# One-hots of a graph network's layers: one ScalarE instruction a tile that writes bytes, and a mask copy moved behind the sum

### What is the reference?

```python
w = jax.nn.relu(edge_attr @ Wn + bn).reshape(E, 16, 16)
msg = jnp.einsum('ei,eio->eo', x[src], w)
sums = jax.ops.segment_sum(msg, dst, num_segments=n_nodes)
cnt = jax.ops.segment_sum(jnp.ones((E,)), dst, num_segments=n_nodes)
aggr = sums / jnp.maximum(cnt, 1.0)[:, None]
return aggr + x @ Wr + b
```

### What does the change do?

In the layers ScalarE makes all eight one-hots, with one instruction a tile: 1/sqrt(|8 (iota - hi) + 2^-12|), which is 64 where they match and at most 0.36 elsewhere, written as an 8-bit integer into the high byte of each bf16 element (64 there is the bf16 value 2.0); the low bytes are cleared once. The counts and sums are thus doubled, and the factor that divides by the counts takes that in. VectorE's one-hot in the layers goes, and its copy of the scatter mask comes behind the sum. The first pass keeps its way.

```diff
-FIRST_ACT_TILE = (2, 1)
+FIRST_ACT_TILE = 2
+STEP, AT_MATCH = 8.0, 2.0 ** -12
+MATCHED = 2.0
...
+        high_byte = onehot[:].bitcast(mybir.dt.uint8).rearrange("p b t (n two) -> p b t n two", two=2)[:, :, :, :, 1]
...
-                link(nc.vector.tensor_scalar(neg_hi[:], hi_f[:], -1.0, None, ALU.mult))
+                link(nc.vector.tensor_scalar(neg_hi[:], hi_f[:], -step, at_match, ALU.mult, ALU.add))
...
                 if ahead:
                     mask_src(g + 1, u + b, 1 - b)
-                one_hots(g, local, b, range(FIRST_ACT_TILE[1]))
+                reduce_group(g, b, S["hi_part"], F)
                 place_mask(g, local, b, 1)
-                reduce_group(g, b, S["hi_part"], F)
                 split_message(g, b, msg, S["red_done"], upto(g, 1, 1))
...
-            split_hi("dst")
-            dve.sem_inc(S["hi_dst_ready"], 1)
+            split_hi("dst", STEP, AT_MATCH)
+            nc.vector.memset(onehot[:], 0.0).then_inc(S["hi_dst_ready"], 1)
...
-                    nc.vector.tensor_scalar(rc_t[:], w_ps[1][:, 0:HI], float(F), 1.0, ALU.mult, ALU.max).then_inc(S["rc_chain"], 1)
+                    nc.vector.tensor_scalar(rc_t[:], w_ps[1][:, 0:HI], float(F), MATCHED, ALU.mult, ALU.max).then_inc(S["rc_chain"], 1)
...
             act.wait_ge(S["hi_dst_ready"], 1)
+            nc.scalar.preload_act_table(ACT.Abs_reciprocal_sqrt)
+
+            def matches(g, local, b):
+
+                act.wait_ge(S["oh_act"], upto(g, 1, 0))
+                act.wait_ge(S["scat_done"], upto(g, 1, 0) - 1)
+                for t in range(G):
+                    ins = nc.scalar.activation(high_byte[:, b, t], iota[:], ACT.Abs_reciprocal_sqrt, scale=STEP,
+                                               bias=neg_hi[:, bass.ds(local * G + t, 1)])
+                ins.then_inc(S["oh_act"], 1)
...
-                one_hots(g, local, b, FIRST_ACT_TILE[1])
+                matches(g, local, b)
...
+            nc.scalar.preload_act_table(ACT.Sqrt)
             layer_norm()
...
             def scatter(g, local, b, k, end=False):
-                pe.wait_ge(S["oh_dve"], upto(g, 1, 1))
+                if k == 0:
+                    pe.wait_ge(S["oh_dve"], upto(g, 1, 1))
```

More of the change, by code:

```diff
@@ L140, in gnn_kernel @@
         whi, wmid, wlow = (w_split[:, n * LAYERS * FF:(n + 1) * LAYERS * FF] for n in range(3))
-        dist = sb("dist", [P, G, HI], bf16)
+        dist = sb("dist", [P, G - FIRST_ACT_TILE, HI], bf16)
+        high_byte = onehot[:].bitcast(mybir.dt.uint8).rearrange("p b t (n two) -> p b t n two", two=2)[:, :, :, :, 1]
         x0_t = sb("x0_t", [P, HI])
@@ L399, in mask_x, with split_hi @@
                     in1=w_ps[0][:, b * 512:b * 512 + N_FETCH[b] * P].rearrange("p (t e) -> p t e", e=P), op0=ALU.is_equal, op1=ALU.mult).then_inc(S["x_mask_done"], 1)
-            def split_hi(k):
+            def split_hi(k, step, at_match):
                 link(nc.vector.tensor_scalar(tmp_i[:], idx[k][:, 0:TILES], 3, None, ALU.arith_shift_right))
                 link(nc.vector.tensor_copy(hi_f[:], tmp_i[:]))
-                link(nc.vector.tensor_scalar(neg_hi[:], hi_f[:], -1.0, None, ALU.mult))
+                link(nc.vector.tensor_scalar(neg_hi[:], hi_f[:], -step, at_match, ALU.mult, ALU.add))
             dve.wait_ge(S["idx_src_in"], 16)
-            split_hi("src")
+            split_hi("src", 1.0, 0.0)
             dve.wait_ge(S["idx_dst_in"], 16)
@@ L548, in first_group @@
                     low_part(g - 1, 1 - b)
-                one_hots(g, g, b, range(FIRST_ACT_TILE[0]))
+                one_hots(g, g, b, range(FIRST_ACT_TILE))
                 if behind:
@@ L742, in between @@
                         nc.scalar.activation(ym[:], ys[:], ACT.Copy).then_inc(S["y_mid"], 1)
-                one_hots(g, g, b, FIRST_ACT_TILE[0], between)
+                one_hots(g, g, b, FIRST_ACT_TILE, between)
                 silu(g, b)
```

### What did one profiled run look like?

The page is one execution under the profiler, slowest core; times in us unless marked ns, Lnnn a source line. Parts: engine busy times, 40 slices in busy tenths (PEclk is TensorE's granted clock), DMA queues, the critical chain, the costliest instruction groups (busy, mean ns, idle before and its releaser), DMA issues.

```text
span 3201.0 us, 72253 instructions
## 1 busy us (share of the span) xinstructions
PE 2757.9 (86%) x18947; PEld 2208.1 (69%) x18947; DVE 3015.7 (94%) x5571; ACT 2656.9 (83%) x4544; POOL 2243.9 (70%) x2359
## 2 busy tenths in 40 slices
PE   5788877888699999999978888888888888888887
PEld 3666666666477777777757777777776777777776
DVE  5999999998799999999979999999998999999998
ACT  4888888888388888888868888888887888888887
POOL 4777777776377777777747777777766777777774
PEclk7999999999799999999989999999998999999999
DMA  7554444444122222222222222222222222222221
GB/s 174 130 134 135 135 135 131 131 135 135 45 64 65 69 64 64 69 65 64 64 54 64 64 69 65 64 65 69 64 52 66 67 67 64 64 70 65 64 66 42
DMA packets 262920, 262.28 MB, mean 82 GB/s; under 512 B 60712, under 2 KB 185048, under 8 KB 262628
## 3 DMA queue, kind: packets, MB, share of 16 engines
q1 hardware_dynamic: 186836, 205.94, 21.4%
q0 software_dynamic: 75488, 54.16, 9.9%
q10 hardware_dynamic: 560, 1.81, 0.1%
HBM read 219.51 MB, written 42.15 MB: 82 GB/s over the span
## 4 chain that ended last, share of the span: by engine, by line
DVE 51%; issue 14%; DVEq 5%; ACT 2%; PE 2%; POOL 1%; DMA 0%; ACTq 0%
DVE msg L473 20%; DVE prod L438 15%; DVE spread L508 8%; DVE onehot L492 3%; DVE rest L479 2%; ACT parts L723 1%; DVE x_masked L527 1%; DVE q L498 1%; DVEq L435 1%; POOL xg L308 1%; DVEq L432 1%; PE acc L915 1%; DVEq L506 1%; DVEq L498 1%; DVEq L646 1%
## 5 line engine op out<-in xcount | busy, mean ns | idle before, releaser
L308 POOL DMA_INDIRECT xg<-node_table,idx_src x1764 | 1666.6, 945 | 711.8 <-issue 455.9
L915 PE MATMUL acc<-onehot,spread 128*128 128x392 bf16 x9408 | 1656.6, 333 | 90.1 <-DVE spread L508 89.4
L915 PEld LDWEIGHTS acc<-onehot,spread 128*128 128x128 bf16 x9408 | 1340.4, 146 | 344.4 <-DVE spread L508 100.7
L700 ACT ACTIVATE dist<-iota,neg_hi 128x392 bf16<-128x392 f16 x2646 | 1394.0, 607 | 0.0
L707 ACT ACTIVATE onehot<-dist 128x2744 bf16<-128x2744 bf16 (+1 forms) x392 | 944.6, 2410 | 33.4 <-PE acc L915 0.3
L473 DVE TENSOR_REDUCE msg<-prod 128x128 f32<-128x2048 f32 (+1 forms) x392 | 786.5, 2006 | 0.0
L508 DVE TENSOR_TENSOR spread<-q,parts 128x1024 bf16<-128x1024 bf16 x1176 | 736.9, 681 | 1.4 <-ACT parts L718 1.4
L438 DVE SCALAR_TENSOR_TENSOR prod<-w_ps,xg 128x512 f32<-128x512 f32 x1176 | 727.4, 679 | 5.5 <-DMA xg<-node_table,idx_src 5.5
L308 POOL DMA_INDIRECT yg<-y_table,idx_dst x588 | 575.2, 978 | 214.6 <-issue 175.6
L855 PE MATMUL w_ps<-w_now,ea 112*128 112x256 bf16 x2352 | 362.9, 278 | 208.1 <-DVE prod L438 208.1
L868 PE MATMUL cnt<-cols_now,tab_parts 98*128 98x256 bf16 x3528 | 441.8, 276 | 7.7 <-ACT xg L792 7.7
(11 more groups left out here) (121 smaller groups left out, 1097.6 us busy)
## 6 DMA issues: line engine op xcount, KB each, us to landing
cols_now<-one_hot_columns SPq DMA_DIRECT2D x294, 196.0 KB
ea<-edge_parts SPq DMA_DIRECT2D x294, 192.0 KB
xg<-node_table,idx_src POOLq DMA_INDIRECT x1764
lo_all<-lo_rows SPq DMA_DIRECT2D x394, 64.0 KB
one_hot_columns<-cols_new SPq DMA_DIRECT2D x50, 392.0 KB
hi_all<-hi_rows SPq DMA_DIRECT2D x50, 196.0 KB
yg<-y_table,idx_dst POOLq DMA_INDIRECT x588
edge_parts<-yh SPq DMA_DIRECT2D x147, 64.0 KB
```

What stands on the lines that cost most here:

```text
L308: pool.indirect_dma_start(out=to[:, b, t * width:(t + 1) * width], out_offset=None, in_=rows, in_offset=bass.IndirectOffsetOnAxis(ap=idx[w ...
L700: ins = nc.scalar.activation(dist[:, t - first, :], iota[:], ACT.Abs, bias=neg_hi[:, bass.ds(local * G + t, 1)])
L915: last = nc.tensor.matmul(acc[:, 0:HI], columns_of[:, :, t], onehot[:, b, t, :], start=False, stop=end and n == 2 and t == G - 1)
```

### What were the times without the change?

| what | value |
|---|---|
| time, median of 3 (lowest to highest) | 3205.87 us (3203.23 to 3209.11) |
| the profiled execution's own time | 3203.06 us |
| its span | 3201.0 us |
| VectorE (DVE) busy | 3015.7 us, 94% |
| TensorE (PE) busy | 2757.9 us, 86% |
| ScalarE (ACT) busy | 2656.9 us, 83% |
| GpSimd (POOL) busy | 2243.9 us, 70% |
| chain that ended last | DVE 51%, issue 14%, DVEq 5% |
| ScalarE `dist<-iota,neg_hi`, line 700 | x2646, 1394.0 us, mean 607 ns |
| ScalarE `onehot<-dist`, line 707 | x392, 944.6 us, mean 2410 ns |
| GpSimd gathers `xg`, line 308 | x1764, 1666.6 us, mean 945 ns |

### What was expected?

VectorE alone would need 7.45 us a group, but GpSimd's gathers hold it at 7.50 to 7.52: 0.27 x 294 = 79 us gained, about 7 us of costs against it, so 3134 us, 8 times in 10 between 3112 and 3162.

### Did it help?

The kernel now needs 2.4% less time.

With the change the kernel took 3129.64 us (median of 4, 3124.44 to 3131.39); before, on the same chip, 3207.49 us (3203.23 to 3210.15). The ratio is 0.9756, 95% interval 0.9739 to 0.9773, so it is 2.3 to 2.6% faster.

What follows compares the result with a forecast made beforehand.

Steps and rivals of the forecast that it cites:

- 0.33 us less for VectorE alone: VectorE in the layers: without its one-hot (0.23 us) and nearly all the mask copy's 0.10, a group falls to 7.45 us.
- ScalarE's room: ScalarE in the layers: eight one-hots at 0.53 us each, 4.2 us together, fit into the group.
- The rival: ScalarE: byte stores or new function take 0.9 us an instruction, about 8.5 us a group, near 3410 us; slower overall 0.07.
- GpSimd stops the gain: GpSimd's six gathers a group, about 1.25 us apart, stop the gain a little before VectorE's 7.45 us.
- its own pace: GpSimd in the layers: its six gathers by themselves take about 7.48 us a group.
- The few longer gathers: GpSimd in the layers: occasional longer gathers raise its 7.48 us a group to 7.50 to 7.52.
- The mechanism that I gave: GpSimd has no lead now, so some gathers land late; with clearing the one-hots, about 7 us.
- All three layers alike: All layers: 294 groups, each gaining the same 0.27 us, 79 us together.
- One-time costs: Against the gain: clearing the one-hots once and some gathers landing late, together about 7 us.
- The first layer: ScalarE, waiting for the scatter two groups back, has almost no slack where counting lengthens TensorE's group; should cost little.

### Why was the prediction right, and which steps of it missed?

The prediction was 3134 us: 0.27 us less in each of 294 groups, and 7 us of costs against it. Measured were 3129.64 us against 3207.49, so the kernel is 2.3 to 2.6% faster.

**The main cause is that VectorE, which sets the pace in the layers, has less to do in each group.** The forecast was 0.33 us less for VectorE alone, from 7.78 to 7.45 us, and this step held. Moving the mask copy alone behind the sum took the group from 7.783 to 7.694 us and the kernel from 3203.36 to 3178.46 us: the copy lies in the wait for the sum's end (2.31 us from sum to subtraction with and without it). The one-hot of 0.23 us is the rest: without it, and with GpSimd out of the way (five gathers a group instead of six), the group took 7.461 us in two layers. With all six gathers, as the change has them, it took 7.491, 7.489 and 7.517 us in the three layers, 0.27 to 0.29 less than before.

**ScalarE's room.** The prediction gave ScalarE's eight one-hots 0.53 us each, 4.2 together, and saw room for them: measured 4.22, with some 2.0 us of waiting ahead of them in a group of layer 2. The shorter work is worth nothing by itself: with byte one-hots for seven tiles and VectorE still making one, the kernel took 3183.07 us and the group 7.694 us, as with the mask copy alone. What I had assumed, that ScalarE could take the eighth tile only in the new form, was wrong: in the old two steps for all eight tiles the kernel took 3137.53 us. There ScalarE is full at 7.502 us a group in layer 2 and over full in layer 1 (7.648). So most of the 78 us comes from taking work off VectorE. The byte form adds about 8 us by the times (3137.53 against 3129.64), about 12 by the ratios to the kernel before on each chip (0.9793 and 0.9756). The Trainium skill, "ScalarE: Activation LUTs", section "What ACT_TABLE_LOAD costs", gives an activation with a bias per partition 280 ns + 0.833 ns an element whatever the function, which for 392 elements would be an estimate of 607 ns; the trace agrees with 607 ns for the old distance and 612 ns for the new function with its byte stores. The rival, that byte stores or the new function would take 0.9 us an instruction, fell with it.

**GpSimd stops the gain at 7.50 to 7.52 us instead of 7.45.** That it stops the gain held, and its own pace was forecast at 7.48 us; measured were 7.491 and 7.489 us in layers 1 and 2. The few longer gathers, which were to make 7.50 to 7.52 of it, did not show there: of the 970 gathers in the middle of these two layers one took over 1 us. Layer 3's 7.517 us lies in that range by luck, as shown below. The mechanism that I gave failed too. I had written that GpSimd would have no lead and that gathers which land late would cost time. VectorE waits for gathers 5.6 us in the whole run, and before 5.5. GpSimd keeps a lead: from the start of a group's last gather to the instruction behind its products (`x_masked`) stay 9.4 us in layer 1, 5.7 late in layer 2 and 7.9 in layer 3, where 10.2 were the rule before. What lengthens the group is that a gather starting just behind one small subtraction of VectorE (`parts<-rest`) lengthens it from 0.29 us to 0.33 to 0.36, in every second group of layer 1. My reading is that VectorE, whenever it runs ahead, comes to stand on that spot and is held there, at GpSimd's own 6 x 1.248 = 7.49 us. The trace fits: in layer 1 the nearest gather's start drifts towards the subtraction over the first groups and then stays within 0.04 us of it to the layer's end. With five gathers a group it went to 7.461 us, and the kernel to 3116.34 us. That GpSimd causes the 0.03 us is shown by this run; that it happens at the port to SBUF, the memory on the chip that both engines read, is argued. The Trainium skill, "SBUF — State Buffer", section "Who interferes with whom", says that a VectorE instruction with two SBUF inputs contends with a GpSimd one that reads SBUF. The trace fits that, but not a block for the other's whole length: the subtraction grew by 0.04 to 0.07 us, the gather lasted 0.94.

**All three layers alike.** The prediction counted 294 equal groups. This failed: layer 3 runs at 7.517 us, and not by GpSimd, since it takes 7.513 with five gathers too. Every second group, the one whose start follows the loop's jump back, has 0.50 us from the subtraction `rest` to the one behind it, in layer 3 of the changed kernel (timeline, VectorE and GpSimd; the second pair is the group without the jump):

```profile
2713.25 0.29 DVE L482 TENSOR_TENSOR rest<-msg 128x128 f32<-128x128 f32 x1
2713.75 0.29 DVE L488 TENSOR_TENSOR parts<-rest 128x128 bf16<-128x128 f32 x1 [0.20 <-DVE rest L482]
2713.86 1.00 POOL L311 DMA_INDIRECT xg<-node_table,idx_src  x1 [0.31 <-issue]
...
2720.86 0.29 DVE L482 TENSOR_TENSOR rest<-msg 128x128 f32<-128x128 f32 x1
2721.19 0.29 DVE L488 TENSOR_TENSOR parts<-rest 128x128 bf16<-128x128 f32 x1
```

In layers 1 and 2 and in all layers before, it is 0.39 there. 0.11 us in every second group is 0.055 a group, about the gap from 7.461 to 7.513. All three kernels without VectorE's layer one-hot have it; the three that keep it, the kernel before among them, have not. The cost of the jump is 98 x 0.052 = 5 us; why it costs more in that one loop was not tried and stays open. GpSimd alone could go faster here too, yet its gathers fall into VectorE's pace with no wait in the trace: in every second group one of them, started 0.11 us behind the subtraction (the last line of the first pair), takes 0.98 to 1.02 us instead of 0.94, which brings GpSimd to 7.517 us as well. So the two engines hold each other in both directions, and in layer 3 it is GpSimd that gives way.

**One-time costs, 7 us for clearing the one-hots and for late gathers.** The start of layer 1 came 8.4 us later, but of other parts: 3.1 us for clearing the one-hots, 1.9 us between the store of the node table and layer 1, 1.28 of them a table load of ScalarE that I had left out, and 3.4 us in the first pass, which the change does not touch and whose cause is open. In the two profiled spans, 71.7 us apart, the layers gave 79.1 us and the rest took 7.4, against 79 and 7 in the prediction. That both come out so close is in part luck: the first is made of three unlike layers, the second of other items than those forecast. The Trainium skill, "ScalarE: Activation LUTs", section "What ACT_TABLE_LOAD costs", gives 1283 ns for that load; the trace agrees with 1.28 us.

**The first layer.** ScalarE, which may start its one-hots only when the scatter two groups back has ended, was to have almost no slack there, at little cost. It cost nothing that can be seen: 7.491 us a group there and 7.489 in layer 2.

### What carries over to other kernels?

When one engine runs without a gap, count what leaves its own list of instructions, by the distance of starts and not by busy time: a small instruction moved into the wait for a long one's result is free, and giving the work to a neighbour pays as long as the neighbour's starts, added up, fit into the new period. Making the neighbour's work shorter pays nothing until then, and here was needed only for one layer of three. Before counting on the whole difference, look for the next pace that lies close by; here it held the first engine in two layers without a single long wait in the profile.

### What did the runs show of the hardware?

- ScalarE writes 8-bit integers to every second byte at the pace of bf16 stores: eight of 392 elements in 4.22 us, against 4.20 us for eight that write bf16.
- VectorE and GpSimd ran at one pace, 7.49 us a group, with no wait on each other in the trace, by a small collision that repeats: a subtraction of VectorE took 0.33 to 0.36 us instead of 0.29 when a gather started within 0.04 us behind it. In layer 3, where the gather started 0.11 us behind it, the gather took 0.98 to 1.02 us instead of 0.94 and the subtraction kept its 0.29.
- The same loop body cost 0.11 us more at its jump back in one of three copies of the code (0.50 against 0.39 us), in the three kernels whose VectorE makes no one-hot in the layers.
